# Perceiver block on one core: cross-attention scores with the keys on the partitions

## Chip, cores and metric

The kernel runs on one core of a Trainium2 chip. The metric is the device time of one execution in microseconds (us).

## The reference

The block has three layers on x (2 rows of 128 tokens, 256 channels): cross-attention to 2048 context keys per row, self-attention over the 128 tokens, and a mixture of 8 experts, two of them weighted per token. The change lies in the cross-attention:

```python
scale = sqrt(128)                        # 16 query heads, 8 key heads of 128
q = (layernorm(x) @ Wq)                  # (2, 16, 128, 128)
k = ctx @ Wk; v = ctx @ Wv               # (2, 8, 2048, 128), each used by two query heads
scores = where(mask, q @ k.T / scale, -inf)
attn = nan_to_num(softmax(scores))       # over 2048 keys
x = x + concat_heads(attn @ v) @ Wo
```

then `x = x + self_attention(layernorm(x))` with causal softmax, normalized and rotated q and k, and `x = x + experts(layernorm(x))`.

## The kernel before

Keys and values are never formed. A prologue folds Wk into the queries (`qp`) and Wv into Wo (`wp_hi`, `wp_lo`), so that scores are products of `qp` with the context itself, and the probabilities multiply the context itself. Products that need accuracy are made of three in a reduced format: a tensor is split into a rounded high part and the low part that rounding lost (`ctx_hi`/`ctx_lo`, `ctxT_hi`/`ctxT_lo`, `qs_hi`/`qs_lo`, `pT_hi`/`pT_lo`, `u_hi`/`u_lo`), and high x high, high x low and low x high are summed in PSUM.

**Pairs and bodies.** The work is cut into 16 pairs: a row of the batch with one key head, hence two query heads of 128 tokens, 256 queries. Eight pairs belong to row 0, eight to row 1. A software pipeline written by hand (`pair_loop`) has 18 bodies of eight slots, i = 0 to 7. Slot i of body p makes a block of 512 scores of pair p; with two slots' delay (slot t = i - 2) it transposes 256 keys x 256 queries of the probabilities of the pair before, and with four slots' delay (t = i - 4) it multiplies them with the context. Each engine has its own instruction stream in this order; semaphores order the streams.

In a slot of body p:
- TensorE makes three products of 512 columns (lines 1072 to 1074), queries on the output's partitions and keys along the columns, into banks 0 and 1 by turns; four transposes of 128x128 of the probabilities (line 1092) into banks 4 and 5 by turns; and six products of 256 columns with the context (lines 1106 to 1108), summed over the pair in bank 6 or 7. In slot 6 it projects the pair before last, with six products.
- VectorE takes the scores of a slot out of PSUM, adds the mask, and gets the running maximum per query in the same instruction (line 1298). It makes the low part of the transposed probabilities (line 1289), from the bank with the transposes and the rounded tile. Per pair it also sums, inverts, makes `u_lo` and adds the projected pair to `att_acc`, scaled by the inverse (line 1263).
- ScalarE makes the exponentials of 1024 scores at a time, with the maximum as bias and the sum as a second result (line 1186), rounds the transposed probabilities from PSUM (line 1176) and makes `u_hi`.
- GpSimd splits the next pair's queries (three operations; the low part is line 935), and does some of row 0's self-attention.

**Beside and behind it.** From body 10 on, row 0's self-attention, router and first experts are placed between slots: the lists `SELF_0` and `EXPERTS_0` give for each step its engine and its slot, counted from the first slot of body 10. The same steps for row 1 and the remaining experts form the tail after body 17. Lines used below for their durations: 737, 754 and 774 (scores, transposes and value products of the self-attention), 511 (evictions of the experts with a bias), 534 to 538 (a root by Newton steps on VectorE), 405 to 413 (the rotation on GpSimd), 922 (low part of the context, prologue, on GpSimd), 1146 (its high part on ScalarE).

**Prologue and queues.** The list `prep` orders the prologue's transposes and products by bank; the mask comes as one transfer that puts both rows on all 128 partitions, and VectorE turns it into an additive bias. SyncE issues all loads of the prologue in order; later, in order, `w_qkv`, then (when the last queries are split) the biases and the weights of the first experts, then (when the last transposes are done) those of the others, because their tiles lie where `probs` lay. The eight steps that fold Wv into Wo run in the slots `WPRIME_AT` of bodies 0 and 1.

Of the kernel before, what the change touches and what calls it, by code (L numbers as in the profile page):

```python
# [13 lines left out]
def perceiver_block(nc, x, ctx, mask, Wq, Wk, Wv, Wo, w_qkv, w_out, q_gain, router_w, router_b,  # L14
# [3 lines left out]
    P = 128  # L18
# [20 lines left out]
    with es:  # L39
# [32 lines left out]
        mask_bias = sb("mask_bias", [P, B, KEYS], bf16)  # L72
# [16 lines left out]
        row_max = sb("row_max", [P, 2, 8], f32)  # L89
        neg_max = sb("neg_max", [P, 2, 2], f32)  # L90
        row_sum = sb("row_sum", [P, 2, 4], f32)
        head_sum = sb("head_sum", [P, 2, 2], f32)
# [8 lines left out]
        r_p = region(2 * 2 * KEYS * 4)  # L101
        r_sm = region(2 * KEYS * 4)
# [11 lines left out]
        o = r_p()  # L114
        probs = sb("probs", [P, 2, 2, KEYS], f32, o)
        o = r_sm()
        scores = sb("scores", [P, 2, KEYS], f32, o)
# [24 lines left out]
        mask_u8 = sb("mask_u8", [P, B, KEYS], u8, o)  # L142
# [13 lines left out]
        o = r_p()  # L156
        gu_b = sb("gu_b", [P, E - EA, DC, TWO_I], f32, o)
# [58 lines left out]
        def bank(k, n=512):  # L216
# [20 lines left out]
        pT_ready, hi_ready, lo_ready = sem("pT_ready"), sem("hi_ready"), sem("lo_ready")
        u_ready, u_hi_ready, u_lo_ready, proj_ready, proj_added = sem("u_ready"), sem("u_hi_ready"), sem("u_lo_ready"), sem("proj_ready"), sem("proj_added")
        wprime_pe, wprime_hi, wprime_lo = sem("wprime_pe"), sem("wprime_hi"), sem("wprime_lo")
        sums_ready, inv_ready = sem("sums_ready"), sem("inv_ready")  # L240
# [5 lines left out]
                ("ctx", 7), ("qp", 7), ("wvT", 0), ("wvT", 1), ("small", 0)]  # L246
# [22 lines left out]
        WPRIME_AT = (0, 1, 2, 3, 4, 5, 8, 9)  # L269

        def pair_loop(eng, body):


            body(0, 0)
            body(1, 1)
            with eng.Fori(1, G // 2) as two:
                body(two * 2, 2)
                body(two * 2 + 1, 3)
# [1104 lines left out]
```

## Time and profile before

| | |
|---|---|
| time, median of 3 runs | 372.96 us (372.85 to 373.06) |
| profiled execution, time | 373.27 us |
| profiled execution, span | 371.5 us |
| TensorE busy | 358.7 us |
| VectorE busy | 279.1 us |
| ScalarE busy | 218.5 us |
| GpSimd busy | 57.0 us |
| mean granted TensorE clock | 1.00 |
| bytes read from HBM | 15.53 MB |

The span runs from the first to the last instruction of the profiled execution; its time is 1.77 us longer. PE is TensorE's matmuls, PEld its weight loads (they overlap), DVE VectorE, ACT ScalarE, POOL GpSimd. A row of a timeline gives the start, the duration of one instruction, the engine, the line, the operation, the tiles written and read, and their shapes. Matmuls overlap in the pipeline, so what a stream of them costs is read from start to start, not from the duration. The stretches in the rows below begin where a body's first score product starts: body 0 at 36.55, body 1 at 48.36, body 2 at 61.38, body 10 at 185.06, body 15 at 275.13, body 16 at 291.15; the tail begins at 311.96.

### The profile page before, as it was taken

The page shows a single profiled execution, that of the slowest core. Times are in us where ns is not written, and L with a number is a line of the kernel's source. Part 1 is how long each engine was busy: PE and PEld are TensorE (multiplying, and loading weights), DVE is VectorE, ACT ScalarE, POOL GpSimd, SP SyncE. Part 2 cuts the span into 40 slices and gives each one's busy share as a digit, 9 for nine tenths or more (in the row PEclk, how much of TensorE's full clock was granted, in tenths as well). Part 3 has the DMA queues.
Part 4 walks back from the last instruction along what each step waited for, and adds up shares of the span by engine and source line. Part 5 has one row for each costly group of instructions (what it writes and reads, how often), then busy time and mean ns, then how long its engine had stood idle before and what let it go on. Part 6 is the DMA issues. An engine that isn't in the chain of part 4 may idle for free.

```text
span 371.5 us, 7208 instructions
## 1 busy us (share of the span) xinstructions
PE 358.7 (97%) x2492; PEld 316.9 (85%) x2492; DVE 279.1 (75%) x796; ACT 218.5 (59%) x466; POOL 57.0 (15%) x107
## 2 busy tenths in 40 slices
PE   5999999999999999999999999999999998799996
PEld 5777879999999998999998888888898997687985
DVE  4265787787787877878797795997578776698766
ACT  2445377656666566655664764788565752486543
POOL 2265011011010110101111230153200001200000
PEclk9999999999999999999999999999999999999999
DMA  6992020000000000000000000000510007600000
GB/s 195 344 303 69 0 88 0 2 0 3 0 0 0 0 0 0 0 2 1 3 0 2 1 2 1 2 0 3 188 40 2 2 2 233 220 0 3 2 15 14
DMA packets 12300, 16.15 MB, mean 43 GB/s; under 512 B 984, under 2 KB 7912, under 8 KB 12272
## 3 DMA queue, kind: packets, MB, share of 16 engines
q1 hardware_dynamic: 11984, 15.53, 13.0%
q8 instruction: 16, 0.26, 0.3%
q10 hardware_dynamic: 288, 0.26, 0.2%
q14 instruction: 12, 0.10, 0.1%
HBM read 15.53 MB, written 0.26 MB: 43 GB/s over the span
## 4 chain that ended last, share of the span: by engine, by line
PE 86%; DVE 5%; ACT 3%; issue 2%; DMA 2%; POOL 0%; SPq 0%; DVEq 0%; ACTq 0%; POOLq 0%
PE ps L1092 14%; PE ps L1072 8%; PE ps L1106 8%; PE ps L1073 8%; PE ps L1074 8%; PE ps L1108 8%; PE ps L1107 8%; PE ps L820 5%; PE ps L1013 4%; PE ps L839 3%; DMA wq_s<-in_L_xattn_Wq_dram 2%; PE ps L1021 2%; PE ps L1049 2%; ACT sm L482 1%; DVE scores L1298 1%
## 5 line engine op out<-in xcount | busy, mean ns | idle before, releaser
L1176 ACT ACTIVATE pT_hi<-ps 128x512 fp32r<-128x512 f32 x128 | 76.4, 597 | 92.7 <-PE ps L1092 87.6
L1289 DVE TENSOR_TENSOR pT_lo<-ps,pT_hi 128x512 fp32r<-128x512 f32 x128 | 88.4, 690 | 51.0 <-ACT pT_hi L1176 50.1
L1106 PE MATMUL ps<-pT_hi,ctx_hi 128*128 128x256 f32 x256 | 82.4, 322 | 0.0
L1092 PEld LDWEIGHTS ps<-ident,probs 128*128 128x128 f32 x512 | 63.3, 140 | 16.3 <-DVE pT_lo L1289 0.5
L1092 PE MATMUL ps<-ident,probs 128*128 128x128 f32 x512 | 76.7, 272 | 0.3 <-ACT probs L1186 0.3
L1186 ACT ACTIVATE probs<-scores,neg_max 128x1024 f32<-128x1024 f32 x64 | 73.1, 1142 | 0.1
L1108 PE MATMUL ps<-pT_hi,ctx_lo 128*128 128x256 f32 x256 | 71.9, 281 | 0.0
L1107 PE MATMUL ps<-pT_lo,ctx_hi 128*128 128x256 f32 x256 | 71.9, 281 | 0.0
L1298 DVE CUSTOM_DVE_ANT_0 scores<-ps,mask_bias,row_max 128x512 f32<-128x512 f32 x96 | 71.3, 742 | 0.2
L1072 PE MATMUL ps<-ctxT_hi,qs_hi 128*128 128x512 f32 x128 | 54.9, 429 | 1.2 <-DVE row_max L1298 1.2
L1073 PE MATMUL ps<-ctxT_lo,qs_hi 128*128 128x512 f32 x128 | 50.5, 394 | 0.0
L1074 PE MATMUL ps<-ctxT_hi,qs_lo 128*128 128x512 f32 x128 | 50.3, 393 | 0.0
L1107 PEld LDWEIGHTS ps<-pT_lo,ctx_hi 128*128 128x128 f32 x256 | 48.7, 190 | 0.0
L1106 PEld LDWEIGHTS ps<-pT_hi,ctx_hi 128*128 128x128 f32 x256 | 48.5, 189 | 0.2 <-DVE pT_lo L1289 0.2
L1108 PEld LDWEIGHTS ps<-pT_hi,ctx_lo 128*128 128x128 f32 x256 | 48.3, 189 | 0.0
L1074 PEld LDWEIGHTS ps<-ctxT_hi,qs_lo 128*128 128x128 f32 x128 | 24.0, 188 | 5.6
L932 POOL COPY q_pair<-qp 128x256 f32<-128x256 f32 (+1 forms) x16 | 6.3, 396 | 140.7 <-PE ps L1074 140.6
L1072 PEld LDWEIGHTS ps<-ctxT_hi,qs_hi 128*128 128x128 f32 x128 | 24.1, 189 | 3.9 <-issue 1.7
L1073 PEld LDWEIGHTS ps<-ctxT_lo,qs_hi 128*128 128x128 f32 x128 | 24.2, 189 | 0.5 <-issue 0.2
L1298 DVE CUSTOM_DVE_ANT_0 scores<-ps,mask_bias 128x512 f32<-128x512 f32 x32 | 21.8, 682 | 0.8 <-PE ps L1074 0.8
L820 PEld LDWEIGHTS ps<-hT,gu_b 128*128 128x128 f32 x160 | 20.0, 196 | 1.3 <-issue 0.5
L820 PE MATMUL ps<-hT,gu_b 128*128 128x128 f32 x160 | 20.5, 282 | 0.0
(173 smaller groups left out, 502.1 us busy)
## 6 DMA issues: line engine op xcount, KB each, us to landing
gu_b<-_L_ffn_gate_up_proj_dram SPq DMA_DIRECT2D x5, 512.0 KB, 8.4
wq_s<-in_L_xattn_Wq_dram SPq DMA_DIRECT2D x4, 512.0 KB, 8.4
wo_s<-in_L_xattn_Wo_dram SPq DMA_DIRECT2D x1, 2048.0 KB, 9.1
gu_a<-_L_ffn_gate_up_proj_dram SPq DMA_DIRECT2D x3, 512.0 KB, 4.6
down_b__107<-in_L_ffn_down_proj_dram SPq DMA_DIRECT2D x6, 256.0 KB, 7.0
ctx_s<-in_ctx_dram SPq DMA_DIRECT2D x2, 512.0 KB, 9.4
w_qkv_s<-in_L_attn_w_qkv_dram SPq DMA_DIRECT2D x1, 768.0 KB, 4.2
wk_s<-in_L_xattn_Wk_dram SPq DMA_DIRECT2D x2, 256.0 KB, 5.4
```

The costliest lines, as they stand in the source:

```text
L820: mm = pe.matmul(gu_bank(b)[:, (j * IC + ic) * T:(j * IC + ic + 1) * T], lhs, hT2[row][:, c, :], start=(c == 0), stop=(c == DC - 1))
L1072: pe.matmul(dst, qh, ctxT_hi[:, b, keys], start=True, stop=False)
L1073: pe.matmul(dst, qh, ctxT_lo[:, b, keys], start=False, stop=False)
L1074: mm = pe.matmul(dst, ql, ctxT_hi[:, b, keys], start=False, stop=True)
L1092: mm = pe.transpose(bank(4 + t % 2)[:, j * P:(j + 1) * P], probs[:, (a - d) % 2, h, kb * P:(kb + 1) * P], ident[:, :])
L1106: pe.matmul(u_bank, ch, hi, start=(kb == 0), stop=False)
L1107: pe.matmul(u_bank, ch, lo, start=False, stop=False)
L1108: mm = pe.matmul(u_bank, cl, hi, start=False, stop=(kb == KB - 1))
L1176: act.activation(pT_hi[:, t % 4, :], bank(4 + t % 2), ACT.Copy).then_inc(hi_ready, 1)
L1186: act.activation(probs[:, par, h, half * 1024:(half + 1) * 1024], scores[:, h, half * 1024:(half + 1) * 1024], ACT.Exp, bias=neg_max[:, pa ...
L1289: dve.tensor_tensor(pT_lo[:, t % 4, :], bank(4 + t % 2), pT_hi[:, t % 4, :].bitcast(f32), ALU.subtract).then_inc(lo_ready, 1)
L1298: dve.tensor_tensor_reduce(scores[:, h, keys], bank(i % 2), mask_bias[:, b, keys], 1.0, row_max[:, par, i - 1:i] if i % 4 else -MASKED, AL ...
```

## The change

- **Scores.** The context is now the fixed operand of each score product and the queries are the moving one. A slot makes two blocks of 128 keys x 256 queries, three products of 256 columns each, into one bank. ScalarE takes each block out of PSUM into `sT`, with the mask as a bias per partition (`mask_col`, made in the prologue by a transpose in place of the broadcast). Two buffers of a pair's scores, `sT0` and `sT1`, alternate.
- **Maximum.** VectorE keeps `key_max`, the elementwise maximum over the slots (512 elements per partition), from slot 1 on, and halves it to `col_m`. In slot 1 of the next body TensorE transposes that twice, VectorE reduces it to `max_t`, TensorE spreads it over all partitions by two products with the identity, and VectorE copies it to `max_b`.
- **Exponentials.** VectorE subtracts `max_b` in place in `sT`, ScalarE makes the exponential in place, 512 elements a slot. No transpose is left. ScalarE rounds `pT_hi` from `sT`, and GpSimd makes `pT_lo` from `sT` and `pT_hi` (VectorE every second one of the last pair).
- **Sums.** Every second slot TensorE multiplies four blocks of probabilities with a matrix of 32 columns of ones, one strip of 32 output partitions each. VectorE copies the strips' sums (`sum_s`), TensorE adds them by two products with a column of 1/32, and VectorE inverts.
- **Elsewhere.** GpSimd's split of the queries is spread over slots 0, 2 and 4. Row 0's rotation moves from GpSimd to VectorE, and its softmax is normalized after the value product, as row 1's was. `WPRIME_AT` becomes wider. SyncE issues the mask early, and the weights of expert 3 (`gu_m`) and the down weights right after `w_qkv`; the other experts' wait for the last products. The first four bodies are written out, so the loop over pairs starts at 4.

The core of the diff:

```diff
-        WPRIME_AT = (0, 1, 2, 3, 4, 5, 8, 9)
+        WPRIME_AT = (1, 3, 5, 8, 9, 10, 11, 12)
...
+        def slot_of(p, t):
+            return sT[p % 2][:, 2 * t:2 * t + 2, :].rearrange("p k n -> p (k n)")
+        MAX_BANK, SUM_BANK = 4, 5
...
@@ SyncE
+            sp.dma_start(gu_m[:, :, :], gu_v[:, EA]).then_inc(gu_in[EA], 16)
+            for e in range(DA, E):
+                sp.dma_start(down_b_[:, e - DA], down_v[:, e]).then_inc(down_in[e], 16)
...
-            sp.wait_ge(pT_ready, G * PAIRS)
+            sp.wait_ge(pv_done, 8 * PAIRS)
...
@@ GpSimd, slot i
+                    if live(a - d) and not (a - d == PAIRS - 1 and t % 2):
+                        pool.wait_ge(hi_ready, 8 * m + i - 10)
+                        pool.tensor_tensor(pT_lo[:, t % 4, :], slot_of(a - d, t), pT_hi[:, t % 4, :].bitcast(f32), ALU.subtract)\
+                            .then_inc(lo_ready, 1)
...
@@ TensorE, slot i
+                    if i == 1 and live(a - 1):
+                        pe.wait_ge(col_max, 8 * m)
...
+                            mm = pe.transpose(bank(MAX_BANK)[:, h * P:(h + 1) * P], col_m[:, h * P:(h + 1) * P], ident[:, :])
...
-                        pe.matmul(dst, qh, ctxT_hi[:, b, keys], start=True, stop=False)
-                        pe.matmul(dst, qh, ctxT_lo[:, b, keys], start=False, stop=False)
-                        mm = pe.matmul(dst, ql, ctxT_hi[:, b, keys], start=False, stop=True)
+                        for j in range(2):
+                            dst = bank(i % 2)[:, j * 2 * P:(j + 1) * 2 * P]
+                            keys = slice((2 * i + j) * P, (2 * i + j + 1) * P)
+                            pe.matmul(dst, ctxT_hi[:, b, keys], qs_hi[:, par, :], start=True, stop=False)
+                            pe.matmul(dst, ctxT_hi[:, b, keys], qs_lo[:, par, :], start=False, stop=False)
+                            mm = pe.matmul(dst, ctxT_lo[:, b, keys], qs_hi[:, par, :], start=False, stop=True)
...
-                        for j in range(4):
-                            kb, h = 2 * t + j // 2, j % 2
-                            mm = pe.transpose(bank(4 + t % 2)[:, j * P:(j + 1) * P],
-                                              probs[:, (a - d) % 2, h, kb * P:(kb + 1) * P], ident[:, :])
...
+                        if t % 2:
...
+                            for strip in range(4):
+                                mm = pe.matmul(ps[32 * strip:32 * strip + 32, at_:at_ + 2 * P], ones[:, :],
+                                               sT[(a - d) % 2][:, 2 * t - 2 + strip, :], start=(t == 1), stop=(t == 7))
+                        mm.then_inc(pv_done, 1)
+                    if i == 1 and live(a - 1):
+                        pe.wait_ge(max_ready, m)
+                        for h in range(2):
+                            mm = pe.matmul(bank(MAX_BANK)[:, (2 + h) * P:(3 + h) * P],
+                                           max_t[:, (a - 1) % 2, h:h + 1].broadcast_to([P, P]), ident[:, :], start=True, stop=True)
...
@@ ScalarE, slot i
+                        act.activation(pT_hi[:, t % 4, :], slot_of(a - d, t), ACT.Copy).then_inc(hi_ready, 1)
...
+                            last = act.activation(sT[a % 2][:, 2 * i + j, :], bank(i % 2)[:, j * 2 * P:(j + 1) * 2 * P], ACT.Identity,
+                                                  bias=mask_col[:, kb:kb + 1])
...
-                        act.activation(pT_hi[:, t % 4, :], bank(4 + t % 2), ACT.Copy).then_inc(hi_ready, 1)
...
+                        act.activation(slot_of(a - d, t), slot_of(a - d, t), ACT.Exp, scale=SCALE).then_inc(exps, 1)
...
@@ VectorE, slot i
-                            dve.tensor_tensor(pT_lo[:, t % 4, :], bank(4 + t % 2), pT_hi[:, t % 4, :].bitcast(f32),
-                                              ALU.subtract).then_inc(lo_ready, 1)
...
-                        dve.tensor_tensor_reduce(scores[:, h, keys], bank(i % 2), mask_bias[:, b, keys], 1.0,
...
+                            dve.tensor_copy(max_b[:, :], bank(MAX_BANK)[:, 2 * P:4 * P]).then_inc(max_copied, 1)
...
+                        dve.tensor_tensor(s_v, s_v, m_v, ALU.subtract).then_inc(d_ready, 1)
...
+                        dve.tensor_tensor(km, slot_of(a, 0) if i == 1 else km, slot_of(a, i), ALU.max).then_inc(col_max, 1)
+                        if i == 7:
...
+                            dve.tensor_tensor(col_m[:, :], key_max[:, 0, :], key_max[:, 1, :], ALU.max).then_inc(col_max, 1)
```

## Rows read from the trace of the kernel before

**Rows 1.** The page, engines: busy us (share of the span) xinstructions.
```profile
PE 358.7 (97%) x2492; PEld 316.9 (85%) x2492; DVE 279.1 (75%) x796; ACT 218.5 (59%) x466; POOL 57.0 (15%) x107
```

**Rows 2.** Stretches: us, each engine's busy time, TensorE's clock, DMA share, GB/s.
```profile
36.55:48.36 11.81, 11.12 (x50) 8.94 (x49) 9.32 (x24) 5.19 (x10) 0.51 (x2) 1.00 0.00 1
48.36:61.38 13.02, 13.02 (x80) 11.34 (x81) 11.40 (x30) 8.59 (x17) 1.71 (x4) 1.00 0.19 62
61.38:185.06 123.68, 123.68 (x882) 112.39 (x881) 98.03 (x246) 76.57 (x138) 11.98 (x25) 1.00 0.00 1
185.06:275.13 90.07, 89.53 (x653) 79.20 (x652) 70.40 (x213) 58.44 (x131) 21.66 (x42) 1.00 0.08 25
275.13:291.15 16.02, 16.02 (x114) 14.32 (x113) 13.67 (x36) 9.83 (x20) 0.57 (x1) 1.00 0.00 1
291.15:311.96 20.81, 20.18 (x166) 19.22 (x165) 14.86 (x45) 12.37 (x29) 1.24 (x2) 1.00 0.15 41
```

**Rows 3.** Timeline of one slot: start, us, engine, line, operation, tiles, count.
```profile
156.01 0.40 PE L1072 MATMUL ps<-ctxT_hi,qs_hi 128*128 128x512 f32 x1
...
156.23 0.69 DVE L1289 TENSOR_TENSOR pT_lo<-ps,pT_hi 128x512 fp32r<-128x512 f32 x1
...
156.71 0.60 PE L1092 MATMUL ps<-ident,probs 128*128 128x128 f32 x4
156.84 0.68 DVE L1298 CUSTOM_DVE_ANT_0 scores<-ps,mask_bias 128x512 f32<-128x512 f32 x1
...
157.07 0.36 PE L1106 MATMUL ps<-pT_hi,ctx_hi 128*128 128x256 f32 x1
...
157.27 0.28 PE L1107 MATMUL ps<-pT_lo,ctx_hi 128*128 128x256 f32 x1
...
157.86 0.39 PE L1072 MATMUL ps<-ctxT_hi,qs_hi 128*128 128x512 f32 x1
```

**Rows 4.** Timeline of TensorE in the tail, self-attention.
```profile
326.27 1.17 PE L737 MATMUL ps<-qkT 32*128 32x128 f32 x32
...
332.99 0.60 PE L754 MATMUL ps<-ident,sm 128*128 128x128 f32 x4
333.52 1.07 PE L774 MATMUL ps<-p1T,vz 128*32 128x128 f32 x16
```

**Rows 5.** Group by form (xcount | busy, mean ns), then timeline: ScalarE's copies, evictions.
```profile
L1146 ACT ACTIVATE ctx_hi<-ctx_s 128x512 fp32r<-128x512 f32 x8 | 5.0, 623 | 0.0
...
302.02 0.62 ACT L511 ACTIVATE gate_r<-ps,gu_biasT 128x128 f32<-128x128 f32 x2
302.52 0.64 ACT L511 ACTIVATE up_r<-ps,gu_biasT 128x128 f32<-128x128 f32 x2
```

**Rows 6.** Group by form, then timelines: GpSimd's low parts, VectorE beside one.
```profile
L922 POOL TENSOR_TENSOR ctx_lo<-ctx_s,ctx_hi 128x512 fp32r<-128x512 f32 x8 | 10.1, 1271 | 16.3 <-ACT ctx_hi L1146 16.3
...
33.69 2.51 POOL L922 TENSOR_TENSOR ctx_lo<-ctx_s,ctx_hi 128x512 fp32r<-128x512 f32 x2 [1.75 <-ACT ctx_hi L1146]
...
154.07 0.74 POOL L935 TENSOR_TENSOR qs_lo<-q_pair,qs_hi 128x256 fp32r<-128x256 f32 x1
...
154.28 0.69 DVE L1289 TENSOR_TENSOR pT_lo<-ps,pT_hi 128x512 fp32r<-128x512 f32 x1 [0.50 <-ACT pT_hi L1176]
```

**Rows 7.** Timeline in the tail: GpSimd rotating, VectorE on 32 elements.
```profile
320.40 0.45 POOL L407 TENSOR_TENSOR rot_b<-qk_c,rope_s 128x128 f32<-128x128 f32 x1
320.51 0.39 DVE L534 SCALAR_TENSOR_TENSOR norm_s<-norm_s 128x32 f32<-128x32 f32 x1
...
320.93 0.78 POOL L410 TENSOR_TENSOR even<-rot_a,rot_b 128x256 f32<-128x256 f32 x1
320.93 0.19 DVE L536 TENSOR_TENSOR norm_s<-norm_s 128x32 f32<-128x32 f32 x1
321.16 0.60 DVE L538 SCALAR_TENSOR_TENSOR norm_s<-norm_s 128x32 f32<-128x32 f32 x1
```

**Rows 8.** Instructions of line 538: ns min/median/max, first and last start.
```profile
L538 DVE SCALAR_TENSOR_TENSOR norm_s<-norm_s x6: 191/192/603, 213.8 to 322.9; 128x32 f32<-128x32 f32 x6
```

More of the change, by code:

```diff
@@ L88, in perceiver_block @@
         ln_rs = sb("ln_rs", [P, 3, B], f32)
[L89 to L92, printed above, removed]
+        ones = sb("ones", [P, 32], f32)
+        part_32 = sb("part_32", [P, 1], f32)
+        key_max = sb("key_max", [P, 2, 2 * P], f32)
+        col_m = sb("col_m", [P, 2 * P], f32)
+        max_t = sb("max_t", [P, 2, 2], f32)
+        max_b = sb("max_b", [P, 2 * P], f32)
+        sum_s = sb("sum_s", [P, 2 * P], f32)
         head_inv = sb("head_inv", [P, 2, 2], f32)
@@ L113, in perceiver_block @@
         ctxT_lo = sb("ctxT_lo", [P, B, KEYS], f32r, o)
[L114 to L117, printed above, removed]
+        sT = [sb("sT0", [P, KB, 2 * P], f32, r_sm()), sb("sT1", [P, KB, 2 * P], f32, r_p())]
         o = r_pt()
@@ L266, in perceiver_block @@
         n_dve = sum("dve" in engines_of(t) for t in prep)
-        WPRIME_AT = (0, 1, 2, 3, 4, 5, 8, 9)
+        WPRIME_AT = (1, 3, 5, 8, 9, 10, 11, 12)
         def pair_loop(eng, body):
[L274 to L278, printed above, removed]
+            for m in range(4):
+                body(m, m)
+            with eng.Fori(2, G // 2) as two:
+                body(two * 2, 4)
+                body(two * 2 + 1, 5)
             for m in range(G, PAIRS + 2):
@@ L1158, in _ @@
                 act.activation(o_, bk, ACT.Copy).then_inc(prep_act, 1)
+            s, v = evacuated(("mask", 0))
+            act.wait_ge(s, v)
             def body(m, a):
@@ new lines, in body @@
+                    if i == 4 and live(a - 2):
+                        dve.wait_ge(pv_done, 8 * (m - 1))
+                        wait_above(dve, sums_ready, m - 2, a - 2)
+                        dve.tensor_copy(sum_s[:, :], bank(SUM_BANK, 2 * P)).then_inc(sum_copied, 1)
+                        dve.wait_ge(u_hi_ready, m - 1)
+                        dve.tensor_tensor(u_lo[:, :], bank(6 + a % 2, 2 * P), u_hi[:, :].bitcast(f32), ALU.subtract).then_inc(u_lo_ready, 1)
+                    if i == 6 and live(a - 2):
+                        dve.wait_ge(sums_ready, m - 1)
+                        dve.reciprocal(head_inv[:, a % 2, :], bank(MAX_BANK)[:, 0:2]).then_inc(inv_ready, 1)
@@ L1327, in body @@
                             .then_inc(wprime_lo, 1)
-                    if i == 4 and live(a - 2):
-                        dve.wait_ge(u_hi_ready, m - 1)
-                        dve.tensor_tensor(u_lo[:, :], bank(6 + a % 2, 2 * P), u_hi[:, :].bitcast(f32), ALU.subtract).then_inc(u_lo_ready, 1)
+                    d = 1 if i >= 3 else 2
+                    t = (i - 3) % 8
+                    if a - d == PAIRS - 1 and t % 2:
+                        dve.wait_ge(hi_ready, 8 * m + i - 10)
+                        dve.tensor_tensor(pT_lo[:, t % 4, :], slot_of(a - d, t), pT_hi[:, t % 4, :].bitcast(f32), ALU.subtract)\
+                            .then_inc(lo_last, 1)
                     run_steps(dve, dve_step, beside('dve', m, i))
+                    if i == 7 and a - 2 == PAIRS - 1:
+                        for h in range(2):
+                            add_head(m - 2, a - 2, h)
             pair_loop(dve, body)
```

300 lines of the change are left out of this document (148 added, 152 removed), and 12 rows, old and new, of the table SELF_0.

## The prediction, made before the kernel was run

> **What bounds the kernel now.** I read the page first: TensorE is busy in 97% of the span [rows 1]. Then the stretches between the starts of the pair bodies: all eight of pairs 2 to 9 together take 123.68 us, 15.46 each, and TensorE's busy time is the whole of it; the five bodies that also carry row 0's self-attention take 90.07 [rows 2]. Then one slot, in order of time: products start at 156.01 and the next slot's at 157.86, so a slot is 1.85 us, with 0.70 for three score products of 512 columns, 0.36 for four transposes, and 0.79 for six products with the context, of which the first, behind the transposes, takes 0.20 and the others 0.118 (0.59 over five) [rows 3]. Nothing waits in it. VectorE and GpSimd are busy 12.3 and 1.5 of a body's 15.46 us [rows 2]. So the cross-attention is TensorE's, and an edit that takes TensorE work away pays only as far as the next engine, or the next shared resource, allows.
>
> **The sum is made** against the profiled execution: span 371.5 us, time 373.27, so 1.77 lies around the span; the median of the runs is 372.96, 0.31 below.
>
> **TensorE: removed and added, per slot.** Removed: four transposes, 0.36, and the 0.08 that the first product behind them loses [rows 3]. Scores become six products of 256 columns, 6 x 0.118 = 0.71 against 0.70. Added: every second slot four products with ones, 32 columns wide, four output strips. The nearest row is the self-attention's product on strips of 32 columns [rows 4]: eight f32 products of 128 columns stand there as 16 records, two to a product, in 1.07 us, the last 0.27 of it; two strips run beside each other, 0.11 a step. Products on four row strips went four at a time at the same step (32 records in 1.17). With 256 columns a step is 0.22, so a group of ones takes 0.43 if four strips run beside each other, 0.86 if two, 1.73 if one. I take 0.43, by the four strips of that row, and 0.09 for each change of strip width, by which the group starts late (333.52, against four transposes of 0.11 from 332.99): 0.61 per two slots. A slot is then 0.71 + 0.71 + 0.31 = 1.73. With small products for maxima and sums (eight steps of 0.11) and the projection, six products of 0.118, a pair needs 8 x 1.73 + 0.9 + 0.7 = 15.4 us. TensorE gains nothing a pair.
>
> The Trainium skill ("TensorEngine Tiling (Array Packing)", Key Properties) says that a change of tiling mode drains TensorE. The 0.09 is what the trace has for that; if a drain cost twice that, a pair would be 16.1, still below the bound found next.
>
> **ScalarE, per slot.** Before: a rounding of 512 columns and half an exponential of 1024. After: two evictions of 256 with a bias, an exponential of 512, a rounding of 512 whose source is now SBUF. A 512 copy in SBUF takes 0.62 [rows 5]; the exponential of the same size is taken at the same; the rounding waits for it on the same engine, so the two don't overlap: 1.24. Evictions with a bias follow each other at 0.25 for 128 columns (0.50 per two [rows 5]); 128 more at a quarter of 0.52 (0.62 less the 0.10 by which neighbours overlap) make 0.38, two 0.76. Less the one overlap, 1.9 a slot, 15.6 a pair with another 0.38 for u_hi. That too is the old 15.46 over again.
>
> **VectorE and GpSimd, per pair.** VectorE gives up 8 x (low part + masked maximum), 8 x 1.22, and gets eight subtractions and seven maxima of 512 elements at 0.61 (start to start, 156.23 to 156.84 [rows 3]), col_m of 256 at 0.35, and seven reads from PSUM of at most 256 columns (max_b, the reduction, sum_s, u_lo, two accumulations, the reciprocal), estimated at 2.8 by that 0.35 and the 0.69 for 512: 12.3, as before. GpSimd gets eight low parts of 512; the same operation on two SBUF tiles takes 1.27, two in 2.51 [rows 6], hence 1.24 from start to start, 9.9 a pair; with the 1.5 of the pair's split of q [rows 2] 11.4. Each alone fits under 15.4.
>
> **They do not fit together.** This is the step on which the forecast rests. In the tail VectorE works on 32 elements while GpSimd works on tiles in SBUF [rows 7]. The VectorE instruction of line 534, which reads two SBUF tiles, starts at 320.51 and ends at 320.90; the GpSimd one that began at 320.40 ended at 320.85. The one of line 538 starts at 321.16, ends at 321.76; GpSimd's began at 320.93 and ended at 321.71. Line 538 takes 0.19 in the median of six and 0.60 here [rows 8]. Both ended 0.05 after GpSimd did: VectorE waited for GpSimd's whole instruction. The other way round, VectorE's line 536 began together with GpSimd's line 410, kept its 0.19, and GpSimd took 0.78 in place of 0.74 [rows 7]. Against that stands VectorE's low part of line 1289, one source in PSUM and one in SBUF: beside GpSimd's 0.74 at 154.07 it keeps its 0.69 at 154.28 [rows 6]. Before the change nearly all of VectorE's work in the loop has a source in PSUM and GpSimd has 1.5 us a pair, so this costs nothing. After it subtractions, maxima and col_m read two SBUF tiles each, and GpSimd reads all the time.
>
> The Trainium skill ("SBUF — State Buffer", Who interferes with whom) makes of this a lock of one read interface for the whole instruction, in whichever order the two come. The trace agrees for VectorE behind GpSimd; for GpSimd behind VectorE rows 7 show only 0.04 lost to an instruction of 0.19. The sum by whole durations is the upper bound below.
>
> So per pair this work runs one after another: 15 x 0.61 + 0.35 = 9.5 on VectorE, 11.4 on GpSimd, 20.9 us. VectorE's 2.8 of reads from PSUM and ScalarE's and TensorE's work (15.6, 15.4) lie beside it. Unknown is what an instruction holds. Lower bound: 0.56 for VectorE (0.61 less the 0.05 seen) and for GpSimd what 512 elements add to its fixed part, 1.06 (twice the difference of 1.27 and the 0.74 for 256 [rows 6]), with 1.2 for q: 18.4 a pair. Upper: whole durations, 0.69 and 1.27, which make 22.4, and nothing of the 2.8 hidden, 25.2. I take start-to-start, 20.9, which rows with 512 elements show.
>
> **The sum** over the bodies of [rows 2]. Body 0 (scores, evictions, maxima; three of the eight steps of weight products, four records of 0.22 each, instead of six): 11.81 to 8.3, -3.5. Body 1 (six subtractions, seven maxima, five low parts): 13 x 0.61 + 0.35 + 5 x 1.24 + 1.5 = 16.0, +3.0. Pairs 2 to 9: 8 x (20.9 - 15.46) = +43.5. The five bodies with self-attention: VectorE had 2 us more a body there (70.40 / 5 against 98.03 / 8 [rows 2]) and gets the rotation that GpSimd had, over half of it hidden under GpSimd's turns, +0.9: 5 x 21.8 - 90.07 = +18.9. Body 15: 21.3 - 16.02 = +5.3. The last two (the last pair's low parts are shared, no scores; the chain of its maximum has no cover): 20.81 to 22, +1. In all +68.2; span 439.7, time 441. Prologue and tail: the mask's broadcast and its 2.3 us on VectorE were covered by TensorE's prologue, as the small mask transfer ahead of wk_s now is by the wait for wq_s; expert 3's weights and the down weights, moved ahead on SP's queue behind the weight products, meet idle DMA (share 0.00 in pairs 2 to 9 [rows 2]); the other experts' are issued at the end of the loop as before, behind the last product instead of the last transpose. Taken at nothing, 0.5 either way.
>
> **New waits.** The maximum goes VectorE, TensorE (transposes), VectorE, TensorE (spread), VectorE before the first subtraction. Queued behind TensorE's wait at slot 1 are the scores of that slot. ScalarE has two and a half slots of older work to cover it, so I put it at nothing; uncovered it is 1 to 2 us a pair.
>
> **Rivals.** (a) The two engines do not get in each other's way on long instructions: VectorE's subtractions keep 0.69 beside GpSimd's. Then ScalarE sets the pair, 15.6, and 2.1 more in the five bodies (58.44 / 5 against 76.57 / 8 [rows 2]): body 0 -3.5, body 1 +1.9, pairs 2 to 9 +1.1, the five -1.6, the rest 0: 371 us, not slower. For it: only short VectorE instructions are seen to wait. Against it: those waited to the end of GpSimd's, whatever their own length. It decides if the median stays under 0.75. (b) No lock, and the strips of ones run two at a time: 1.94 a slot, 17.1 a pair; 8 x 1.6, 5 x 19.7 - 90.07 = +8.4, the rest 0: 394. One at a time would make 20.6 a pair and the forecast's time from another cause. (c) The lock holds whole durations and hides nothing: 25.2 a pair: -3.5 + 4.2 + 77.9 + 40.4 + 10.1 + 5 = +134, 507.
>
> **Chances.** The forecast, 402 (18.4 a pair: -3.5 + 1.2 + 23.5 + 6.4 + 2.8 = +30.4, less 2 for the last bodies) to 482 (some 23.6 a pair): 82%. (c), above 482: 7%. (a): 7%, of which 4 faster and 2 within 0.2%. (b): 4%. Faster by over 0.2% (about what this kernel's measurement can tell from no change) 4%, within 2%, slower 94%. The point is 441, the range 402 to 482.
>
> **What would show it.** Right: VectorE's subtraction and maximum with means of 1 us or more where 0.69 is their own, GpSimd's low part above 1.27, VectorE and GpSimd together busy for nearly all of a body, TensorE near 75% with no transposes of probabilities, bodies of 20 to 22 us. Wrong: those means at 0.69 and 1.27 with ScalarE busy throughout (a), a group of ones at 0.9 or more (b), or a granted clock under 1.00, since TensorE then pauses in every slot; it was 1.00 in every body of before [rows 2], so no price is put on it.

## The result: 464.4 us, 24% slower, and the profile after

| | before | after |
|---|---|---|
| time, median | 373.01 us (4 runs, 372.85 to 373.08) | 464.4 us (4 runs, 461.46 to 469.3) |
| ratio to before | 1 | 1.2425 (1.2322 to 1.2528) |
| profiled execution | 373.27 us | 461.82 us |
| span | 371.5 us | 460.0 us |
| granted TensorE clock | 1.00 | 0.992 (0.960 to 0.992 over the runs) |

One of the four runs, 469.3 us, counts as slow: it is left out of the ratio and is in the median.

The page's engine line of the changed kernel answers to [rows 1]: TensorE falls from 97% to 86%, and GpSimd rises from 57 to 229 us.

```profile
PE 395.5 (86%) x3039; PEld 324.6 (71%) x3039; DVE 374.8 (81%) x683; ACT 318.0 (69%) x722; POOL 229.3 (50%) x207
```

The stretches of the changed kernel, with the columns of [rows 2] (length, each engine's busy time, TensorE's clock, DMA share, GB/s): body 0, body 1, pairs 2 to 9, the five bodies with row 0's self-attention, body 15, the last two bodies, the tail.

```profile
35.81:44.67 8.86, 8.55 (x62) 8.06 (x61) 5.64 (x11) 7.50 (x19) 0.18 (x1) 1.00 0.01 2
44.67:64.40 19.73, 16.29 (x114) 13.39 (x115) 17.16 (x24) 15.76 (x34) 8.35 (x8) 1.00 0.42 148
64.40:232.19 167.79, 141.85 (x1156) 115.44 (x1152) 146.32 (x184) 126.29 (x265) 108.80 (x89) 1.00 0.00 1
232.19:350.57 118.38, 100.25 (x826) 82.23 (x823) 102.98 (x185) 89.39 (x211) 69.27 (x59) 0.99 0.06 19
350.57:371.00 20.43, 18.67 (x152) 15.19 (x150) 18.29 (x28) 15.17 (x34) 11.28 (x10) 1.00 0.00 1
371.00:400.47 29.47, 23.93 (x182) 18.58 (x183) 24.76 (x51) 16.20 (x35) 11.99 (x10) 0.94 0.06 11
400.47:460.00 59.53, 53.43 (x400) 46.23 (x398) 44.53 (x168) 31.20 (x102) 3.56 (x6) 1.00 0.10 36
```

| stretch | before | after | change | forecast |
|---|---|---|---|---|
| ahead of body 0 | 36.55 | 35.81 | -0.7 | 0 |
| body 0 | 11.81 | 8.86 | -3.0 | -3.5 |
| body 1 | 13.02 | 19.73 | +6.7 | +3.0 |
| pairs 2 to 9 | 123.68 | 167.79 | +44.1 | +43.5 |
| five bodies | 90.07 | 118.38 | +28.3 | +18.9 |
| body 15 | 16.02 | 20.43 | +4.4 | +5.3 |
| last two | 20.81 | 29.47 | +8.7 | +1 |
| tail | 59.55 | 59.53 | 0.0 | 0 |
| sum | 371.5 | 460.0 | +88.5 | +68.2 |

A pair takes 20.97 us (167.79 / 8), where 20.9 was forecast.

The costliest groups of the page (tiles written and read, count | busy us, mean ns of one | idle time of the engine before them and what ended it), then the spread of three VectorE groups and of GpSimd's low part (ns min/median/max).

```profile
L960 POOL TENSOR_TENSOR pT_lo<-sT,pT_hi 128x512 fp32r<-128x512 f32 x124 | 172.0, 1388 | 141.6 <-ACT pT_hi L1204 141.6
...
L1336 DVE TENSOR_TENSOR key_max<-key_max,sT 128x512 f32<-128x512 f32 x96 | 102.5, 1067 | 27.9 <-ACT sT L1209 27.4
L1315 DVE TENSOR_TENSOR sT<-sT,max_b 128x512 f32<-128x512 f32 x128 | 117.5, 919 | 0.6
```

```profile
L1315 DVE TENSOR_TENSOR sT<-sT,max_b x128: 664/680/1794, 50.5 to 392.6; 128x512 f32<-128x512 f32 x128
...
L1336 DVE TENSOR_TENSOR key_max<-key_max,sT x96: 674/1140/1761, 40.0 to 371.1; 128x512 f32<-128x512 f32 x96
L1336 DVE TENSOR_TENSOR key_max<-sT x16: 692/1143/1149, 38.6 to 355.3; 128x512 f32<-128x512 f32 x16
...
L960 POOL TENSOR_TENSOR pT_lo<-sT,pT_hi x124: 1259/1285/1773, 52.7 to 393.0; 128x512 fp32r<-128x512 f32 x124
```

The same instruction of 512 elements takes 0.66 us at the least and 1.79 at the most. The timeline of the changed kernel shows what lies beside the long ones.

```profile
160.39 0.68 DVE L1315 TENSOR_TENSOR sT<-sT,max_b 128x512 f32<-128x512 f32 x1
...
160.55 1.66 POOL L960 TENSOR_TENSOR pT_lo<-sT,pT_hi 128x512 fp32r<-128x512 f32 x1 [0.63 <-ACT pT_hi L1204]
...
163.32 1.26 POOL L960 TENSOR_TENSOR pT_lo<-sT,pT_hi 128x512 fp32r<-128x512 f32 x1
163.34 1.79 DVE L1315 TENSOR_TENSOR sT<-sT,max_b 128x512 f32<-128x512 f32 x1
...
165.05 0.68 DVE L1336 TENSOR_TENSOR key_max<-key_max,sT 128x512 f32<-128x512 f32 x1
```

The subtraction that began at 163.34, 0.02 behind GpSimd's low part, ended at 165.13, 0.55 behind the low part's end at 164.58. Before the change such waits were seen on 32 elements only [rows 7]. The maximum that began with GpSimd idle (165.05) took 0.68. At 160.55 it is GpSimd that waits: the subtraction ahead of it ended at 161.07, and the low part took 1.66 in place of 1.27.

### The profile page after: what moved, and what is told of

Read it like the earlier page. It is cut to its first block, busy times and chain, and to the rows that moved or that the text cites. A ratio compares the mean times of both kernels' runs of the same rounds, so it can differ in the third digit from the quotient of the medians.

```text
span 460.0 us, 8513 instructions
## 1 busy us (share of the span) xinstructions
PE 395.5 (86%) x3039; PEld 324.6 (71%) x3039; DVE 374.8 (81%) x683; ACT 318.0 (69%) x722; POOL 229.3 (50%) x207
## 4 chain that ended last, share of the span: by engine, by line
DVE 36%; ACT 26%; PE 20%; issue 15%; DMA 1%; POOL 1%; SPq 0%; DVEq 0%; ACTq 0%; POOLq 0%
DVE sT L1315 13%; DVE key_max L1336 12%; ACT sT L1209 9%; ACT sT L1224 7%; ACT pT_hi L1204 5%; PE ps L818 4%; PE ps L1024 3%; PE ps L837 2%; DVE col_m L1340 2%; PE ps L1032 2%; ACT sm L483 1%; DMA wq_s<-in_L_xattn_Wq_dram 1%; DVE u_lo L1346 1%; ACT sm L486 1%; PE ps L1060 1%
## 5 line engine op out<-in xcount | busy, mean ns | idle before, releaser
L960 POOL TENSOR_TENSOR pT_lo<-sT,pT_hi 128x512 fp32r<-128x512 f32 x124 | 172.0, 1388 | 141.6 <-ACT pT_hi L1204 141.6
L1224 ACT ACTIVATE sT<-sT 128x512 f32<-128x512 f32 x128 | 80.9, 632 | 75.5 <-DVE sT L1315 75.3
L1336 DVE TENSOR_TENSOR key_max<-key_max,sT 128x512 f32<-128x512 f32 x96 | 102.5, 1067 | 27.9 <-ACT sT L1209 27.4
L1315 DVE TENSOR_TENSOR sT<-sT,max_b 128x512 f32<-128x512 f32 x128 | 117.5, 919 | 0.6
L1209 ACT ACTIVATE sT<-ps,mask_col 128x256 f32<-128x256 f32 x256 | 105.6, 466 | 8.9 <-PE ps L1093 8.3
L1204 ACT ACTIVATE pT_hi<-sT 128x512 fp32r<-128x512 f32 x128 | 80.9, 632 | 4.8
L1091 PE MATMUL ps<-qs_hi,ctxT_hi 128*128 128x256 f32 x256 | 81.2, 317 | 0.3 <-ACT sT L1209 0.3
L1092 PE MATMUL ps<-qs_lo,ctxT_hi 128*128 128x256 f32 x256 | 72.4, 283 | 0.0
L1093 PE MATMUL ps<-qs_hi,ctxT_lo 128*128 128x256 f32 x256 | 72.2, 282 | 0.0
L1092 PEld LDWEIGHTS ps<-qs_lo,ctxT_hi 128*128 128x128 f32 x256 | 48.9, 191 | 0.4 <-issue 0.2
L922 POOL TENSOR_TENSOR ctx_lo<-ctx_s,ctx_hi 128x512 fp32r<-128x512 f32 x8 | 10.1, 1273 | 15.4 <-ACT ctx_hi L1176 15.4
```

What stands on the lines that cost most here:

```text
L960: pool.tensor_tensor(pT_lo[:, t % 4, :], slot_of(a - d, t), pT_hi[:, t % 4, :].bitcast(f32), ALU.subtract)\
L1091: pe.matmul(dst, ctxT_hi[:, b, keys], qs_hi[:, par, :], start=True, stop=False)
L1092: pe.matmul(dst, ctxT_hi[:, b, keys], qs_lo[:, par, :], start=False, stop=False)
L1093: mm = pe.matmul(dst, ctxT_lo[:, b, keys], qs_hi[:, par, :], start=False, stop=True)
L1204: act.activation(pT_hi[:, t % 4, :], slot_of(a - d, t), ACT.Copy).then_inc(hi_ready, 1)
L1209: last = act.activation(sT[a % 2][:, 2 * i + j, :], bank(i % 2)[:, j * 2 * P:(j + 1) * 2 * P], ACT.Identity, bias=mask_col[:, kb:kb + 1])
```

## The experiments

All times are medians of four runs; the kernel before ran beside them at 372.9 to 373.5. "A pair" is a sixth of bodies 3 to 8, the same six in every kernel. Their row of the changed kernel, 21.03 us a pair, is the one to compare with:

```profile
85.13:211.32 126.19, 106.51 (x869) 86.62 (x865) 110.09 (x139) 94.75 (x199) 81.63 (x67) 1.00 0.00 1
```

### Which exclusion: maxima, subtractions, both

The maximum reads the score bank:

```diff
+                        if i != 2:
+                            wait_above(pe, col_max, 8 * m + i - 2, 8 * a + i - 2)
...
-                        dve.tensor_tensor(km, slot_of(a, 0) if i == 1 else km, slot_of(a, i), ALU.max).then_inc(col_max, 1)
+                        dve.tensor_tensor(km, slot_of(a, 0) if i == 1 else km, bank(i % 2), ALU.max).then_inc(col_max, 1)
```

> Only the second source of seven of the eight maxima moves from sT in SBUF to the score bank in PSUM (taken before the mask is added). Lock theory: those 7 x 0.61 = 4.3 us a pair no longer exclude GpSimd, what is left is 8 x 0.61 + 0.35 + 11.4 = 16.6; pairs of 16.6 to 17.5 us in place of 21.1, maxima back to 0.69 us, about 410 us in all (400 to 422). Rival, the chain of handovers (subtraction, exponential, rounding, low part, product): the maxima are not in it, pairs stay at 20 to 21 us, and the time within 6 us of the changed kernel's 464.

The subtraction reads the spread maximum from bank 3, which nothing else uses between body 1 and body 10 (`spread_bank` is 3 for pairs 1 to 7):

```diff
-                        m_v = max_b[:, :].unsqueeze(1).broadcast_to([P, 2, 2 * P])
+                        m_v = (bank(3)[:, 2 * P:4 * P] if spread_bank(a - d) == 3 else max_b[:, :]).unsqueeze(1).broadcast_to([P, 2, 2 * P])
```

> For pairs 1 to 7 alone the subtraction reads the spread maximum from a PSUM bank of its own in place of its copy in SBUF; nothing else. Lock theory: 7 x 0.61 + 0.35 + 11.4 = 16.0 us exclude each other, bodies 3 to 8 go from 21.1 to 16 to 17 us, bodies from 10 on stay, time about 436 us (430 to 444). Rival, the chain of handovers: the subtraction's mean falls from 0.92 to 0.69 us, so at most 1.9 us a pair, bodies of 19 us or more, time 450 or more.

Both edits together:

> The maxima of all pairs read PSUM (before the mask), the subtractions of pairs 1 to 7 too. Lock theory: GpSimd's 11.4 us a pair run beside VectorE; ScalarE's 15.8 us set bodies 3 to 8 at 15.8 to 16.8 us; time 3 to 6 us below that with the maxima alone. Rival, the chain of handovers: bodies stay at 19 us or more. If GpSimd's low parts themselves were the limit, bodies would stay above those of the kernel without low parts by 1 us or more.

The low parts left out (`if False` ahead of GpSimd's instruction, and of VectorE's in the last pair; TensorE waits for `hi_ready`):

```diff
-                            hi, lo = pT_hi[:, t % 4, j * 2 * P:(j + 1) * 2 * P], pT_lo[:, t % 4, j * 2 * P:(j + 1) * 2 * P]
+                            hi, lo = pT_hi[:, t % 4, j * 2 * P:(j + 1) * 2 * P], pT_hi[:, t % 4, j * 2 * P:(j + 1) * 2 * P]
```

> The low part of the probabilities is left out: GpSimd (and VectorE in the last pair) doesn't make it, and TensorE multiplies the high part a second time in its place. Lock theory: only GpSimd's 1.5 us of the queries' split excludes VectorE, 9.5 + 1.5 = 11 us; ScalarE's 15.8 sets pairs of 15.8 to 16.5 us; time 395 to 408; VectorE's subtractions and maxima at 0.69, its small operations of line 589 at 0.2 in place of 1.2 us. Rival, ScalarE and VectorE are themselves too slow beside each other: pairs stay above 18 us.

| kernel | time, us | a pair, us | TensorE busy in it |
|---|---|---|---|
| changed | 464.4 | 21.03 | 17.75 |
| maxima from PSUM | 424.73 | 17.94 | 17.10 |
| subtractions from PSUM, pairs 1 to 7 | 438.91 | 17.06 | 16.83 |
| both | 418.04 | 16.96 | 16.75 |
| no low parts | 395.7 | 16.49 | 16.41 |

The rows of bodies 3 to 8, with the columns of the stretches above, in this order, one kernel to a fence: the maxima, the subtractions, both, no low parts.

```profile
81.73:189.39 107.66, 102.61 (x868) 85.84 (x865) 84.78 (x139) 95.19 (x199) 79.96 (x67) 1.00 0.00 1
```

```profile
83.62:185.97 102.35, 100.98 (x869) 85.76 (x865) 89.11 (x139) 95.01 (x199) 75.48 (x67) 1.00 0.00 1
```

```profile
80.80:182.57 101.77, 100.47 (x869) 85.77 (x865) 74.38 (x139) 94.47 (x199) 70.09 (x67) 1.00 0.00 1
```

```profile
78.75:177.67 98.92, 98.43 (x868) 84.94 (x864) 76.73 (x139) 94.51 (x199) 11.72 (x19) 1.00 0.00 1
```

And the maximum with its second source in PSUM (ns min/median/max), with GpSimd at work as before:

```profile
L1339 DVE TENSOR_TENSOR key_max<-key_max,ps x96: 670/689/691, 40.3 to 334.5; 128x512 f32<-128x512 f32 x96
L1339 DVE TENSOR_TENSOR key_max<-sT,ps x16: 673/688/690, 38.8 to 320.5; 128x512 f32<-128x512 f32 x16
```

One operand's place decides: the longest of 112 maxima takes 0.691 us where the median was 1.14, and a pair loses 3.1 us though no engine got less to do. The subtractions alone do the same. The handover theory, which kept 19 us or more in the second run and 20 in the first, is out. The sizes expected were mostly a little low. The pair with the maxima stays above the 16.6 to 17.5 expected, at 17.94 (and its time, 424.73, above 422); with the subtractions 17.06 stands against 16 to 17, with both 16.96 against 15.8 to 16.8. The last row tells a part of it: with nothing in the way TensorE is busy in 16.41 of 16.49 us, so a pair has a floor near 16.4, not 15.8, and TensorE sets it, not ScalarE (94.51 / 6 = 15.75 busy, where 15.6 was forecast). That floor is 1 us above the 15.46 of the kernel before [rows 2], and none of the kernels run here came below its 373 us.

### What else makes a pair: the order on VectorE, and more work on GpSimd

All low parts on VectorE (GpSimd's block is switched off, VectorE's last block of the slot loses its condition on the last pair):

```diff
-                    if a - d == PAIRS - 1 and t % 2:
+                    if live(a - d):
 
                         dve.wait_ge(hi_ready, 8 * m + i - 10)
```

> All low parts of the probabilities move from GpSimd to VectorE, same operands in SBUF. Lock theory: nothing of 512 columns is left on GpSimd, so VectorE's own work sets the pair: 9.5 + 2.8 + 8 x 0.61 = 17.2 us, up to 18.7 with GpSimd's 1.5 of the queries' split in its way; time 415 to 430. If the engines did not exclude each other, giving VectorE 4.9 us more a pair could not make the pair shorter: 21 us or more, time 464 or more.

It was 455.34 us and 20.94 a pair (125.63 / 6), though VectorE was busy in only 17.58 of it: the expectation failed. The waits of bodies 3 to 8 (who waited <- for whom: us in total, times, longest) show a ring. TensorE's weight loads wait for the low part; ScalarE for TensorE's scores, which stand behind those products; VectorE's maximum for ScalarE; and the low part stands behind the maximum.

```profile
PEld ps L1115 <- DVE pT_lo L1361: 24.8, 23, 1.7
...
DVE key_max L1336 <- ACT sT L1209: 19.7, 25, 2.1
ACT sT L1209 <- PE ps L1093: 18.0, 25, 1.7
```

So the same instructions with that block moved up, right behind the subtraction:

> As the kernel with all low parts on VectorE, but in each slot VectorE makes the low part right behind the subtraction, ahead of the reads from PSUM and of the maximum. If the pairs of 20.7 us there came from a ring of waits through the queues (low part behind the slot's maximum, which waits for ScalarE's eviction, which waits for TensorE's scores, which stand behind the products that wait for the low part), the ring opens and pairs fall to 17.4 to 18.7 us, time 420 to 435. If VectorE's 17.6 us and the way they interleave with ScalarE set the pair whatever the order, pairs stay above 20 us and the time above 450.

418.94 us, 17.66 a pair. TensorE's weight loads waited 24.8 us for the low part in six bodies, now 1.4; ScalarE's wait for scores falls from 18.0 to 4.6. The row of bodies 3 to 8, and two of their waits:

```profile
80.29:186.27 105.98, 101.84 (x869) 85.53 (x865) 104.24 (x187) 94.55 (x199) 15.12 (x19) 1.00 0.00 1
```

```profile
ACT sT L1209 <- PE ps L1093: 4.6, 8, 0.8
...
PEld ps L1115 <- DVE pT_lo L1321: 1.4, 6, 0.3
```

VectorE is busy in 17.37 of 17.66: the sum 17.2 holds once the order lets it. Both steps tell something about the changed kernel: 4.9 us more work on VectorE a pair, and the pair is 3.4 shorter, because GpSimd is out of its way. (A low part also takes 0.68 us on VectorE where GpSimd needs 1.27; what that is worth in the chain isn't separated.)

The other direction, GpSimd given more to do in its idle third:

```diff
+                        if a - d < PAIRS - 1:
+                            wait_above(pool, spare_done, 8 * m + i - 12, 8 * a + i - 12)
+                            pool.tensor_tensor(spare[:, i % 2, :], xt[:, 0, :], xt[:, 1, :], ALU.add).then_inc(spare_done, 1)
...
```

> The changed kernel with one more instruction on GpSimd behind each low part of pairs 0 to 14: an addition of two tiles of 128x256 in SBUF into a spare tile that nobody reads, 0.72 us by itself. GpSimd is idle a third of a pair. Lock theory: the 8 x 0.72 = 5.8 us exclude VectorE, pairs go from 21.1 to 26 to 27 us, time 540 to 560. If the pair were set by handovers and GpSimd had room, pairs rise by less than 2 us, time below 495.

501.69 us, 23.83 a pair: between the two, 2.8 more than the changed kernel for 5.8 us of added work. The row of bodies 3 to 8 and GpSimd's two groups (ns min/median/max):

```profile
89.39:232.36 142.97, 110.01 (x868) 87.57 (x864) 119.05 (x139) 98.38 (x199) 142.97 (x115) 1.00 0.00 1
```

```profile
L962 POOL TENSOR_TENSOR pT_lo<-sT,pT_hi x124: 1264/1711/1767, 52.4 to 431.0; 128x512 fp32r<-128x512 f32 x124
...
L966 POOL TENSOR_TENSOR spare<-xt x120: 724/1185/1287, 53.8 to 415.1; 128x256 f32<-128x256 f32 x120
```

GpSimd is now busy in all of 142.97 us, waiting included. Its medians, 1.711 and 1.185, stand 0.447 and 0.461 above their least: that is what one 512-column instruction of VectorE holds it up when the two always stand behind each other, not 0.61. The sum with 0.45: 15 x 0.45 + 0.2 (col_m) + 11.4 + 5.8 = 24.1, measured 23.83. Without the addition the same sum is 18.4, and the changed kernel's pair is 21.03: 2.7 us a pair above what two engines that always have work would need, and the added work went partly into them.

An attempt to take those 2.7 away, VectorE's maximum one slot later:

```diff
+                    e, k = (1, 7) if i == 0 else (0, i - 1)
+                    if live(a - e) and i != 1:
+                        dve.wait_ge(st_ready, 8 * (m - e) + k + 1)
...
```

> The changed kernel with VectorE's running maximum one slot later: slot i takes the block that was evicted in slot i - 1, the last block and col_m come in slot 0 of the next body. The instructions and their operands stay; only VectorE no longer stands before an eviction of the same slot. By the run with more work on GpSimd, a 512-column instruction of VectorE holds GpSimd up for 0.45 us, so 15 x 0.45 + 0.2 + 11.4 = 18.4 us a pair exclude each other and 2.7 of the 21.1 are something else. If that is the ring of waits (scores, eviction, maximum, subtraction, exponential, rounding, low part, products, scores), pairs fall to 18.4 to 19.5 us and the time to 435 to 450. If the exclusion alone makes 20.9 by whole durations, pairs stay above 20.5 us and the time above 458.

467.08 us, 21.20 a pair: not as expected. The waits of bodies 3 to 8, changed kernel first:

```profile
POOL pT_lo L960 <- ACT pT_hi L1204: 45.2, 43, 2.0
ACT sT L1224 <- DVE sT L1315: 28.7, 18, 1.8
...
DVE key_max L1336 <- ACT sT L1209: 15.7, 24, 0.9
...
PE ps L1079 <- DVE col_m L1340: 6.1, 6, 1.1
```

```profile
PE ps L1079 <- DVE col_m L1340: 11.8, 6, 2.1
ACT sT L1224 <- DVE sT L1315: 10.1, 9, 1.7
DVE max_b L1311 <- PE ps L1131: 10.0, 6, 2.7
```

In the changed kernel VectorE stands 15.7 us in six bodies before ScalarE's evictions (2.6 a pair), ScalarE 28.7 before VectorE's subtractions, and GpSimd 45.2 before ScalarE's roundings. The later maximum removes that wait, but the chain of the maximum is now late: VectorE waits 10.0 us for the spread (2.7 at the longest) and TensorE 11.8 for col_m. One wait was traded for another. The granted clock was 0.97 in the six bodies, but the first three of them, at 1.00, took 21.02 each, so the clock is not what kept the pair. That the 2.6 before the evictions make up the 2.7 is therefore not shown. What a pair would take with both gone wasn't tried.

### Body 1, body 13

The weight products back in the slots of before:

```diff
-        WPRIME_AT = (1, 3, 5, 8, 9, 10, 11, 12)
+        WPRIME_AT = (0, 1, 2, 3, 4, 5, 8, 9)
```

> The eight weight products return to the slots of the kernel before (six in body 0, two in body 1). If the prediction's body 1 was 3.7 us too short because it left out five weight roundings on ScalarE (0.60) and five low parts on VectorE (0.69), body 1 goes from 19.7 to 16 to 17 us and body 0 from 8.9 to 10.5 to 12.5; the time stays within 2 us. Rival, the start of the pipeline (no pair older than one to cover the first maximum): body 1 stays above 18.5 us.

466.51 us. Bodies 0, 1 and 2:

```profile
35.78:47.22 11.44, 11.13 (x75) 10.32 (x73) 7.65 (x14) 9.63 (x22) 0.19 (x1) 1.00 0.01 1
47.22:64.81 17.59, 14.90 (x102) 12.26 (x102) 15.42 (x20) 13.10 (x28) 8.20 (x7) 0.90 0.47 166
64.81:86.42 21.61, 18.43 (x148) 14.56 (x145) 17.97 (x23) 16.91 (x37) 14.47 (x12) 1.00 0.00 1
```

Body 1 falls by 2.1 to 17.59, above what was expected; in it the clock is 0.90. So three of the five weight steps explain 2.1 of its excess of 3.7 over 16.0, and 1.6 stays, the clock's part in it not separated. Bodies 0 to 2 together are 50.64 against 49.32: it has to be paid somewhere.

Row 0's first transposes one slot later, and one exponential for four heads:

```diff
-            ("T0", "pe", 25), ("T0", "act", 26), ("S2", "act", 28), ("T1", "pe", 28),
+            ("T0", "pe", 26), ("T0", "act", 27), ("S2", "act", 28), ("T1", "pe", 28),
```

> In row 0's self-attention the first transposes (T0) and their copy move one slot later; nothing else. If body 13's 26.9 us come from TensorE standing before T0 for VectorE's second maximum, with the scores of the pair queued behind, body 13 loses 1.1 to 2.4 us. If they come from ScalarE's 23 us of work in that body, it changes by less than 0.5 us.

```diff
+                if b == 0:
+                    four = sm1[b][:, 4 * g:4 * g + 4, :].rearrange("p g t -> p (g t)")
+                    last = act.activation(four, four, ACT.Exp, bias=stat_s[b][:, 1, 4 * g:4 * g + 1])
...
```

> Row 0's self-attention makes one exponential for four heads in place of four with sums of their own (the heads' own maxima and sums are left out). ScalarE has 1.3 us less in each of four steps, three of which lie in body 13. If ScalarE's work sets body 13, it goes from 26.9 to 23 us and the time falls by 3.5 to 5; if the order of the queues does, body 13 stays above 25.5.

Body 13 of the changed kernel, then of the two:

```profile
301.79:328.66 26.87, 21.20 (x188) 17.18 (x185) 20.03 (x50) 23.14 (x71) 13.14 (x12) 1.00 0.01 2
```

```profile
301.94:328.07 26.13, 21.01 (x189) 17.15 (x185) 19.64 (x50) 23.15 (x71) 12.82 (x12) 1.00 0.01 2
```

```profile
303.10:327.76 24.66, 20.93 (x188) 17.11 (x184) 21.20 (x50) 19.41 (x42) 13.29 (x12) 1.00 0.01 2
```

The order of the queues is worth 0.7 us, ScalarE's 3.7 us of exponentials 2.2: both fell between what the theories expected, and both count (one profile each, all three at a clock of 1.00 in this body). The times, 462.76 and 463.43, lie within the spread of the changed kernel's own runs.

## Why the prediction was right, point by point

**Direction, mechanism and range: right.** 464.4 lies in 402 to 482, 23 above the point. VectorE's instructions with two sources in SBUF and GpSimd's wait for each other; moving one source of one instruction to PSUM takes 3.1 to 4.0 us off a pair. The Trainium skill ("SBUF — State Buffer", Who interferes with whom) has it in both orders; the prediction had seen only VectorE wait. The timeline at 160.55 and GpSimd's 0.45 show the other order, with less lost than VectorE's whole 0.68. Of the signs named, the maximum's mean (1.07), the low part's (1.39) and the bodies of 20.97 came as told; the subtraction's mean, 0.92, fell short of 1, and TensorE was busy in 84% of a pair (17.75 of 21.03 us), not 75%.

**Pairs 2 to 9, +43.5 against +44.1: right by two errors that cancel, which is luck.** From the start and end of each record of bodies 3 to 8, a pair of 21.03 us divides so: in 13.60 GpSimd is busy (81.63 / 6, its waiting included), in 6.24 more one of VectorE's instructions with two sources in SBUF runs and GpSimd is idle, in 1.19 neither works. So VectorE's instructions cost 8.4 of the pair (13.60 + 6.24 less GpSimd's own 11.4), where the sum has 9.5; and the 1.19 in which neither works the sum put at nothing. One error is about as large as the other. GpSimd is idle because it waits for ScalarE's roundings, 45.2 us in the six bodies. Had it always had work, the price of 0.45 would make 18.4; that the prediction's lower bound is 18.4 too is chance, since it came from other prices. "ScalarE has two and a half slots of older work to cover it, so I put it at nothing" is where the prediction let such waits go: TensorE stands 6.1 us in six bodies before col_m, 1.0 a pair, in that very chain, and GpSimd, ScalarE and VectorE stand in others that it didn't list. Which of them costs the pair how much isn't settled.

**The upper layer of the sum, TensorE 15.4: too low by 1.0.** Without low parts a pair is 16.41 of TensorE. In that kernel the group of ones costs 0.76 (the next two products start at 136.13 and 136.35, the last one ahead of the group at 135.35, products being 0.12 apart), not 0.61:

```profile
135.35 0.28 PE L1117 MATMUL ps<-pT_hi,ctx_lo 128*128 128x256 f32 x1
135.56 0.64 PE L1124 MATMUL ps<-sT,ones 128*32 128x256 f32 x8
136.13 0.38 PE L1091 MATMUL ps<-qs_hi,ctxT_hi 128*128 128x256 f32 x1
136.35 0.28 PE L1092 MATMUL ps<-qs_lo,ctxT_hi 128*128 128x256 f32 x1
```

The four groups of a pair make 3.0 in place of 2.4, and the small products for the maximum and the sums, read from start to start in the same pair, 1.3 in place of 0.9. The prediction's 16.1, with the change of strip width at twice its price, came nearer; it lies above ScalarE's 15.6, the bound found next, and below the 20.9 alone. The 16.41 decides rival (a): without the lock the pair is TensorE's at 16.4 to 17, not ScalarE's at 15.6, and the change would not reach 371 either. Its criterion, a median under 0.75, was badly chosen: the subtraction's median is 0.680, because 88 of the 128 take 0.72 or less, and the mean is 0.92. Rival (b), strips of ones two at a time, needed 0.9 or more a group: out. Rival (c), whole durations and nothing hidden, gave 25.2 a pair: out.

**Body 1, +3.0 against +6.7.** The sum counted what excludes GpSimd and left out five of the eight weight steps, which the diff puts there, each with a rounding on ScalarE and a low part of 0.69 on VectorE. Taking three away gave 2.1 back.

**The five bodies, +18.9 against +28.3.** "Over half of it hidden" failed. The sum let a body with self-attention take 0.9 us more than a pair. It takes 2.7 more (118.38 / 5 against 20.97), about what it took before, 2.6 (90.07 / 5 against 15.46 [rows 2]). That the exclusion adds it isn't shown: without the low parts these bodies stand even 3.6 above that kernel's pair of 16.49, with TensorE busy in 94 of 100 us:

```profile
194.10:294.31 100.21, 94.10 (x826) 79.57 (x823) 75.87 (x186) 88.56 (x211) 10.44 (x16) 1.00 0.06 22
```

What each engine's part of the self-attention adds wasn't separated. Small instructions of VectorE that read SBUF do stand behind a whole low part. Line 589, on 4 elements (ns min/median/max), in the changed kernel:

```profile
L589 DVE TENSOR_SCALAR stat_s<-stat_s x8: 169/170/1248, 299.0 to 420.2; 128x4 f32<-128x4 f32 x8
```

Four of its eight lie in these bodies and took 3.07 us together in place of 0.68, of a miss of 9.4. Body 13 adds what the runs above show: ScalarE's steps aren't spread evenly, as the division by five had it.

**The last two, +1 against +8.7.** Here the router's small instructions meet the last low parts:

```profile
375.74 2.52 POOL L960 TENSOR_TENSOR pT_lo<-sT,pT_hi 128x512 fp32r<-128x512 f32 x2 [1.95 <-ACT pT_hi L1204]
...
375.86 1.24 DVE L628 TENSOR_TENSOR cmp_a<-lg 128x64 f32<-128x64 f32 x1
...
377.02 1.32 DVE L629 TENSOR_TENSOR cmp_b<-lg 128x64 f32<-128x64 f32 x1
```

Lines 628 and 629 take 1.24 and 1.32; the kernel before has 0.21 and 0.22 for them (its timeline, at 295.59 and 295.72). Together with lines 644, 667 and 682 they lose 5.2 us against the shortest of the same instructions and shapes. From body 15 on the kernel without low parts takes 99.42 us, the changed one 109.41, the one before 96.39: 10 of the 13 us hang on the low parts (VectorE's share of the last pair's among them).

**The clock.** "No price is put on it" left something out. In the last two bodies TensorE is busy in 1.41 of 2.50 us, and then the granted clock is 0.57:

```profile
371.00:373.50 2.50, 1.41 (x8) 0.97 (x8) 2.38 (x3) 1.20 (x3) 1.86 (x2) 1.00 0.01 3
373.50:377.40 3.90, 3.55 (x19) 2.52 (x20) 3.87 (x8) 2.41 (x4) 1.95 (x3) 0.57 0.00 0
```

Products of 256 columns then start 0.21 apart (374.70, 374.91) in place of 0.12, which is about the lower of the two levels, 1.2 GHz of 2.4. It differs from run to run: 461.46 us goes with a mean clock of 0.992, 466.99 with 0.978. The prediction counted a clock under 1.00 as a sign against itself because TensorE pauses in every slot. In bodies 3 to 8 it stayed at 1.00 all the same, with TensorE busy in 106.51 of 126.19 us; with the later maximum it was 0.97 there, with 106.78 of 127.19.

## What to carry to other kernels

Before moving elementwise work from PSUM to SBUF, or to GpSimd, count which VectorE instructions then read two SBUF tiles while GpSimd reads SBUF: they run one after another, and the small ones wait for the large. One source left in PSUM was enough to escape here, and giving VectorE the work (with the block ahead of what waits for other engines) can be shorter than sharing it. A sum per engine is a floor; look for the ring of in-order queues that keeps the pair above it, since the same instructions in another order were worth 36 us here.

## What the runs showed of the hardware

- The exclusion costs both sides alike: whoever comes second loses the rest of the other's instruction, less 0.12 to 0.13 us. The subtraction at 163.34 found 1.24 of GpSimd's low part left and took 1.11 longer than its 0.68; the low part at 160.55 found 0.52 of the subtraction left and took 0.40 longer than its least. All 121 subtractions and maxima that began beside a GpSimd instruction and were held up ended 0.54 to 0.56 behind it. GpSimd's 0.45 fits: that is the 0.55 left of VectorE's instruction when the next one of GpSimd begins, less some 0.1.
- A VectorE instruction with a single SBUF source waits as well: line 589 scales 4 elements per partition and took up to 1.248 us where its median is 0.170; without GpSimd's low parts none of the eight takes more than 0.425. The Trainium skill ("SBUF — State Buffer", Who interferes with whom) lists copies and tensor_scalar among those that can take both ports; the trace agrees for tensor_scalar.
- Four strips of 32 columns do run beside each other: eight records of 256 columns in 0.57 us from start to the next product, where the prediction's estimate from [rows 4] for two at a time is 0.86.
